# Interleaving pointwise blocks with single tap groups, and moving a Gram product behind the next tile's first taps

## The diff under test

The slot is cut in three (`thirds`), and on every engine a pointwise block follows one tap group in the first tile, two in the second. The Gram product of the first tile lies behind the first tap group of the second tile instead of in front of it. The Gram product of the second tile stays behind the slot's last block, which now has only one block between the last tap group and it. SyncE stores two blocks of the second slot before it loads the next tile, the third block after. The parts of the normalisation are placed anew between the blocks.

```diff
--- before.py
+++ after.py
@@ -275,6 +275,10 @@
                 return [v_unit(n, t, Q_SET[(n * NV + t) % 3], n % 2, n // 2) for n in made for t in range(NQ, NB)]
             return [q_unit(it * PER + EARLY_Q + i, t, Q_SET[t]) for t in range(NQ)]
 
+        def thirds(units):
+            n = -(-len(units) // 3)
+            return units[0:n], units[n:n + 1], units[n + 1:]
+
         def v_units(u, s):
             it = turn(u)
             last = isinstance(it, int) and it == MAIN - 1
@@ -509,13 +513,15 @@
                 final = late and it == ITERS - 1
                 store_y(b, q_slot(it, 0, late))
                 q_refill(b, u, 0, late, ahead)
+                first, second, third = thirds(q_slot(it, 1, late))
+                store_y(b, first + second)
                 if final:
                     sp.wait_ge(tile_full, 2 * BANKS_T + (b * TILES + TILES - 1) * BANKS_T)
                     settled(sp)
                     load_values(b, 0, 0, 1, 1)
                 else:
                     load_tile(b, it + 1, 0, rows_for(it, 0))
-                store_y(b, q_slot(it, 1, late))
+                store_y(b, third)
                 q_refill(b, u, 1, late, ahead)
                 if final:
                     load_values(b, 0, 1, 2, 2)
@@ -778,18 +784,25 @@
 
             def q_turn(b, u, late, rooted):
                 it = turn(u)
-                tile_high(b, it, 0, range(0, 3))
-                if rooted:
-                    root(b * 2 + 1, GROUPS)
-                step(b, q_slot(it, 0, late), b, q_norm(u, 0, late))
-                tile_high(b, it, 0, range(3, BANKS_T))
-                step(b, q_slot(it, 1, late), b, q_norm(u, 1, late))
-                tile_high(b, it, 1, range(0, BANKS_T))
+                for i in range(2):
+                    at = q_norm(u, i, late)
+                    for j, units in enumerate(thirds(q_slot(it, i, late))):
+                        tile_high(b, it, 0, range(i * 3 + j, i * 3 + j + 1))
+                        if rooted and i == 0 and j == 2:
+                            root(b * 2 + 1, GROUPS)
+                        y_high(b, units)
+                        if at and j < 2:
+                            normalise_hi(b, at, (range(0, 2), range(2, 3))[j])
                 if late and it == MAIN:
                     for t in range(NV):
                         act.wait_ge(y_stored[t], 16 + (b + 1) * LOADS * 16)
                         settled(act)
-                step(b, q_slot(it, 2, late), b, q_norm(u, 2, late))
+                at = q_norm(u, 2, late)
+                for j, units in enumerate(thirds(q_slot(it, 2, late))):
+                    tile_high(b, it, 1, range(2 * j, 2 * j + 2))
+                    y_high(b, units)
+                    if at and j < 2:
+                        normalise_hi(b, at, (range(0, 2), range(2, 3))[j])
 
             def values(b, it, s):
                 for q in range(BANKS_V):
@@ -1024,28 +1037,28 @@
 
             def q_turn(b, it, late, summed, opening, final):
                 pe.wait_ge(y2_loaded[0], (b * ITERS + it + 1) * 16)
-                qk_taps(b, it, 0, range(0, 3))
-                pe.wait_ge(y2_rest_loaded, (b * ITERS + it + 1) * 16)
-                settled(pe)
-                slot = q_slot(it, 0, late)
-                if summed:
-                    z_sums(b - 1)
-                    pointwise(b, slot[0:1])
-                    pe.wait_ge(zsum_read, 1 + b)
-                    settled(pe)
-                    pointwise(b, slot[1:])
-                else:
-                    pointwise(b, slot)
-                qk_taps(b, it, 0, range(3, BANKS_T))
-                pointwise(b, q_slot(it, 1, late))
+                for i in range(2):
+                    if i == 1:
+                        pe.wait_ge(y2_rest_loaded, (b * ITERS + it + 1) * 16)
+                        settled(pe)
+                    for j, units in enumerate(thirds(q_slot(it, i, late))):
+                        qk_taps(b, it, 0, range(i * 3 + j, i * 3 + j + 1))
+                        if summed and i == 0 and j == 1:
+                            z_sums(b - 1)
+                            pe.wait_ge(zsum_read, 1 + b)
+                            settled(pe)
+                        pointwise(b, units)
                 if opening:
                     pe.wait_ge(y_split, 3 + unit(b, EARLY_Q, 0))
                     settled(pe)
                     gram_edge(True)
-                gram_tile(b, it, 0, TOUT)
                 pe.wait_ge(y2_loaded[1], (b * ITERS + it + 1) * 16)
-                qk_taps(b, it, 1, range(0, BANKS_T))
-                pointwise(b, q_slot(it, 2, late))
+                for j, units in enumerate(thirds(q_slot(it, 2, late))):
+                    qk_taps(b, it, 1, range(2 * j, 2 * j + 1))
+                    if j == 0:
+                        gram_tile(b, it, 0, TOUT)
+                    qk_taps(b, it, 1, range(2 * j + 1, 2 * j + 2))
+                    pointwise(b, units)
                 gram_tile(b, it, 1, H - (TILES - 1) * TOUT if final else TOUT)
 
             def v_tile(b, it, s, owner, units):
@@ -1379,17 +1392,21 @@
 
             def q_turn(b, u, late, summed, ahead):
                 it = turn(u)
-                tile_low(b, it, 0, range(0, 3))
-                if summed:
-                    z_final(b - 1, b * 2, b * 2 + 1)
-                step(b, q_slot(it, 0, late), b, q_norm(u, 0, late))
-                q_stats(b, u, 0, late, ahead)
-                tile_low(b, it, 0, range(3, BANKS_T))
-                step(b, q_slot(it, 1, late), b, q_norm(u, 1, late))
-                q_stats(b, u, 1, late, ahead)
-                tile_low(b, it, 1, range(0, BANKS_T))
-                step(b, q_slot(it, 2, late), b, q_norm(u, 2, late))
-                q_stats(b, u, 2, late, ahead)
+                for i in range(3):
+                    at = q_norm(u, i, late)
+                    for j, units in enumerate(thirds(q_slot(it, i, late))):
+                        if i < 2:
+                            tile_low(b, it, 0, range(i * 3 + j, i * 3 + j + 1))
+                        else:
+                            tile_low(b, it, 1, range(2 * j, 2 * j + 2))
+                        if summed and i == 0 and j == 1:
+                            z_final(b - 1, b * 2, b * 2 + 1)
+                        if at and j == 0:
+                            normalise_scale(b, at)
+                        y_low(b, units)
+                        if at and j == 1:
+                            normalise_lo(b, at)
+                    q_stats(b, u, i, late, ahead)
 
             def v_tile(b, it, s, owner, units, quads=(), norm=None, final=False):
                 last_t, last_s = before(it, s)
```

## The program it belongs to

```python
# x: (8, 192, 128, 128) float32
def _L0_conv_ref(x, w_qkv, w_dw, temperature, w_proj):     # 4 heads of 48 channels
    qkv = jnp.einsum('bchw,oc->bohw', x, w_qkv)
    qkv = lax.conv_general_dilated(qkv, w_dw, (1, 1), 'SAME', feature_group_count=3 * c, ...)
    q, k, v = jnp.split(qkv, 3, axis=1)
    ...
    q = _l2norm(q)
    k = _l2norm(k)
    attn = jnp.einsum('bhcn,bhdn->bhcd', q, k) * temperature[None]
    attn = jax.nn.softmax(attn, axis=-1)
    out = jnp.einsum('bhcd,bhdn->bhcn', attn, v)
    ...
    return jnp.einsum('bchw,oc->bohw', out, w_proj)

x = x + _L0_conv_ref(_gn(x), L0_conv_w_qkv, L0_conv_w_dw, L0_conv_temperature, L0_conv_w_proj)
x = x + _L1_conv_ref(_gn(x), L1_conv_weights, L1_conv_bias)
```

## The kernel as it stood

| | |
|---|---|
| median of 3 runs | 5957.98 us (5955.64 to 5980.49) |
| profiled execution, its own time | 5974.93 us |
| its span | 5973.3 us |
| PE busy | 5170.1 us (87%) |
| DVE busy | 3755.0 us (63%) |
| ACT busy | 2913.6 us (49%) |
| POOL busy | 1678.5 us (28%) |
| mean granted TensorE clock | 0.952 |
| HBM traffic | 229 GB/s over the span |

### Its profile

The page is one execution under the profiler, slowest core; times in us unless marked ns, Lnnn a source line. Parts: engine busy times, 40 slices in busy tenths (PEclk is TensorE's granted clock), DMA queues, the critical chain, the costliest instruction groups (busy, mean ns, idle before and its releaser), DMA issues. The chain is left out here.

```text
span 5973.3 us, 264369 instructions
## 1 busy us (share of the span) xinstructions
PE 5170.1 (87%) x107186; PEld 4340.5 (73%) x107186; DVE 3755.0 (63%) x7968; ACT 2913.6 (49%) x6260; POOL 1678.5 (28%) x1682
## 2 busy tenths in 40 slices
PE   0799989888998899888989898989998899978887
PEld 0577767777777777776777677767777777867777
DVE  6665666566656766576656665666567665555655
ACT  0453445344544445344534453445444453467777
POOL 7102620064005600361017300740056003811111
PEclk9899999999999999999999999999999999988988
DMA  5898889887997899788978798889977996699998
GB/s 158 214 254 217 228 218 254 213 222 207 253 240 208 212 238 252 203 216 227 254 206 232 206 255 217 225 212 241 251 205 213 235 250 177 173 275 294 307 295 263
DMA packets 1677458, 1377.17 MB, mean 231 GB/s; under 512 B 1295776, under 2 KB 1474800, under 8 KB 1657200
## 3 DMA queue, kind: packets, MB, share of 16 engines
q1 hardware_dynamic: 1651184, 1266.80, 79.2%
q0 software_dynamic: 25600, 100.67, 5.9%
HBM read 819.34 MB, written 547.90 MB: 229 GB/s over the span
## 5 line engine op out<-in xcount | busy, mean ns | idle before, releaser
L895 PE MATMUL bank<-bands,space 128*128 128x48 f16 x76032 | 2120.0, 184 | 262.3 <-issue 170.3
L895 PEld LDWEIGHTS bank<-bands,space 128*128 128x128 f16 x76032 | 2058.9, 98 | 337.3 <-issue 203.5
L1233 DVE TENSOR_TENSOR space<-bank,space 128x512 f16<-128x512 f32 (+1 forms) x1280 | 810.3, 639 | 610.0 <-ACT space L719 606.4
L719 ACT ACTIVATE space<-bank 128x512 f16<-128x512 f32 (+1 forms) x1280 | 716.9, 560 | 824.8 <-PE bank L880 435.2
L735 ACT ACTIVATE rows_sp<-bank 128x384 f16<-128x384 f32 (+1 forms) x1056 | 497.6, 481 | 914.4 <-PE bank L895 910.2
L1248 DVE TENSOR_TENSOR rows_sp<-bank,rows_sp 128x384 f16<-128x384 f32 (+1 forms) x1056 | 556.4, 544 | 597.3 <-ACT rows_sp L735 590.1
L672 POOL MEMSET space<- 128x384 f32 x8 | 3.3, 418 | 2991.6 <-DVE m L1335 2991.6
L880 PE MATMUL bank<-xa_hi,w 128*128 (+1 forms) x2048 | 629.7, 389 | 100.3 <-DVE xb L1226 69.8
L1618 ACT ACTIVATE mixed_out<-bank,shift,t_sd 128x128 f32<-128x128 f32 x1536 | 556.6, 474 | 172.3 <-PE bank L1600 128.9
L880 PE MATMUL bank<-xb,w 128*128 (+1 forms) x2048 | 625.9, 388 | 3.5 <-issue 3.5
L955 PE MATMUL bank<-m,rows_sp 128*128 128x192 f16 x5120 | 590.1, 249 | 24.7 <-DVE space L1268 16.6
(11 more groups left out here) (154 smaller groups left out, 8438.8 us busy)
## 6 DMA issues: line engine op xcount, KB each, us to landing
y_scratch<-space SPq DMA_DIRECT2D x768, 288.0 KB, 7.6
space<-y_scratch SPq DMA_DIRECT2D x176, 864.0 KB, 6.6
space<-y_scratch SPq DMA_DIRECT2D x88, 1728.0 KB, 7.8
space<-yv_scratch SPq DMA_DIRECT2D x176, 864.0 KB, 4.6
stage<-in_x SPq DMA_DIRECT2D x480, 256.0 KB, 4.2
zin<-z_scratch SPq DMA_DIRECT2D x64, 1536.0 KB, 7.7
out<-mixed_out POOLq DMA_DIRECT2D x64, 1536.0 KB, 9.1
z_scratch<-space SPq DMA_DIRECT2D x168, 576.0 KB, 5.2
```

Source lines behind the costliest of these rows:

```text
L719: nc.scalar.activation(slab[:, :, 0, 1:1 + W], rows(bank[:, 0:nr * W]), ACT.Copy).then_inc(y_hi, 1)
L895: last = nc.tensor.matmul(bank[:, i * BAND:i * BAND + nr * TC], tile[:, g_in + i, dx:dx + W], bands[:, w_low, g_band + i, dx, 0:nr * TC], ...
L1233: nc.vector.tensor_tensor(slab[:, :, 1, 1:1 + W], rows(bank[:, 0:nr * W]), slab[:, :, 0, 1:1 + W], ALU.subtract).then_inc(y_split, 1)
```

## On the chip

The edit cost 2.2% of the run time.

The changed kernel took 6097.92 us (median of 4 runs, 6085.4 to 6099.9) against 5962.42 us before, a ratio of 1.0218 with a 95% interval of 1.0191 to 1.0245: 135 us slower.

The account below looks back on a forecast made before the run. It took TensorE as nearly full (28.92 of 30.40 us a turn), DMA share 1.00. Net 2.1 + 0.4 - 1.3 = 1.2 us in 72 turns, 86 us, less about 8: 5958 + 78 = 6036 us, range 5890 to 6110.

Parts of the forecast that it names:

- the gain of the last two turns of each image: Tap phase, the 16 late turns without normalisation: about 8 us off in all.
- the store wait: ScalarE must wait for the single slab's store, back about 7 us later, before copying first-tile tap groups 5 and 6.
- a single tap group of cover: First tile's Gram product needs group 6 with one tap group before it, so it waits about 2.1 us.
- bank wait: Tap phase, TensorE waiting for VectorE's late split of a tap bank: 1.3 us a turn, taken as hidden.
- 2.1 us ahead of the first Gram product: Tap phase, first tile: the Gram product waits for group 6, with split and normalise work in between.
- 0.4 us ahead of the second: Second tile's Gram product, now one block (1.1 us) behind the last tap group, waits some 0.4 us.
- The other side's case: Tap phase: evenly spaced stores land in 5 or 6 us, winning 0.7 us a turn, 5896 us; chance of faster 0.32.

## Looking back

### Why the prediction was right, and where it was short

The prediction was 6036 us, slower, within 5890 to 6110; measured were 6098 us against 5962 before. Direction and mechanism held, the size was too small: 78 us forecast, 135 measured. Two misses of opposite sign partly cancel in the total, so that it lies in the range is in part luck: the slow clock had no term (some 64 us over the 64 turns measured, the second to ninth of each image), and the gain of the last two turns of each image was put 29 us too low.

**The main cause.** In the changed order ScalarE takes its copies of the tap groups 5 and 6 behind the copies of the next slot's pointwise blocks, and the first of those waits until a store from the block's only staging slab has landed. TensorE's Gram product needs group 6 and waited 2.6 us a turn for it, where before it waited for nothing. Two runs show both halves of this. With SyncE issuing the slot's first two stores ahead of the tile load instead of behind it, and no other engine's order altered, that wait fell to 0.00 and the time to 5959 us, with a new wait of 1.15 us a turn for the later load. With ScalarE and VectorE taking the tap copies one place earlier, and SyncE's order as in the changed kernel, it fell to 0.12 and the time to 5860 us, 1.6% under the kernel before. There the store took as long as in the changed kernel, 8.1 us against 8.2 on average over the second to ninth turns of all images; only less stands behind the wait for it.

**Which part of the change.** The Gram move alone took 5968 us, ratio 0.9994 (0.9972 to 1.0015): no effect by itself. The interleaving alone took 6224 us. The prediction named the store wait ahead of the copies of groups 5 and 6, and a single tap group of cover for the Gram product; the full statement is that the interleaving brings the loss, and that moving the Gram product back by a tap group takes 126 us of it away (6224 to 6098 us). The interleaving moves the parts of the normalisation too, and no run moved those alone: how much they add to the wait is not shown.

**TensorE's wait, step by step.** For a turn with normalisation the prediction took 1.3 us of bank wait a turn away and put 2.1 us ahead of the first Gram product and 0.4 us ahead of the second, a net 1.2 us. The traces show idle time of taps and pointwise blocks falling from 1.65 to 0.22 us, and waits of 2.61 and 0.42 us: a net 1.6 us. The second wait came out as forecast. The first was 0.5 us longer. The prediction gave its 2.1 us without parts, so the 0.5 us can't be put to one of them. What the trace shows is a chain of 5.4 to 5.5 us in every such turn, from ScalarE's getting past the store to the Gram product (2267.69 to 2273.20 us in one of them): copies of two blocks and two tap groups, ScalarE's part of the normalisation, two subtractions of 0.69 us for it on VectorE, and the split. The cover, on the other hand, is more than the one tap group that the prediction names: the slot's last block (from 2268.86 us) and a tap group (from 2269.94) lie between group 6 and the Gram product.

**What failed: the clock.** The prediction's sum had no term for it. A turn grew by 2.60 us, of which waits are 1.6; the other 1.0 us is longer busy time, for the most part TensorE at half clock after the longer wait: 2.35 us a turn in such stretches instead of 0.64. In one turn of the trace the Gram product after the wait took 2.91 us instead of 2.16 and the next tap group 2.12 instead of 1.37, together 1.5 us lost in 3.4 us at half clock; at that price the 1.71 us more are an estimated 0.75 us, and where the rest of the 1.0 us comes from is not shown. Filling the wait with 38 matmuls of zeros brought these stretches down to 0.05 us and the time to 6032 us, though filler and rest of the wait together (2.30 and 0.55 us a turn) held the Gram product up for longer than the 2.61 us had: the slow clock costs by itself, here about 1.0 us a turn (33.27 to 32.28 us).

**What failed: the late turns.** The prediction gave the 16 turns without normalisation a gain of 8 us in all. They went from 31.95 to 29.61 us each, 37 us in all; their idle time ahead of the taps fell from 3.1 to 1.6 us and the half clock from 6.6 to 2.5. The expected benefit of the smoother order is real there, and it is hidden by the loss in the other turns. The parts add up: over the 64 turns measured, 64 times 2.60 is 166 us, less 37 us is 129 us, which is what the eight tap phases grew by between an image's first and last second-tile Gram product (2474 to 2603 us). The first turn of each image lies outside that count.

**The other side's case.** It was that evenly spaced stores would land in 5 to 6 us and that ScalarE would hardly wait. The median from issue to landing did fall, from 7.6 to 4.9 us over all 768 stores. But the three stores that matter still followed the tile load and took 7.4, 6.5 and 5.2 us in a turn of the trace; the first, for which ScalarE waits, took 8.2 us on average. A median over all stores does not speak for those on the critical chain. In the run with two stores in front of the load those two landed after 2.9 us on average and the third, behind the load, after 7.4.

**The DMA engines.** A DMA share of 1.00 in the kernel before looked like a floor under any gain. It is none: with the tap copies one place earlier a turn took 29.78 us on average instead of 30.67, and one of them reads (us, busy time of PE, PEld, DVE, ACT and POOL, clock, DMA share, GB/s):

```profile
2204.39:2233.71 29.32, 28.85 (x669) 23.02 (x669) 19.14 (x33) 16.07 (x31) 0.00 (x0) 1.00 1.01 266
```

Averaged over the 64 turns, the same 7.7 to 7.8 MB a turn moved at 261 GB/s with a share of 0.99, where the kernel before had 252 GB/s with 1.00.

### What to carry to other kernels

When work is interleaved more finely, look in each engine's queue for what now stands behind a wait that used to be last. Here the wait for a store that releases a staging slab cost the Gram product 0.00 us a turn behind the copies that it needs, in the kernel before, and 2.61 us ahead of two of them, with 5.4 to 5.5 us from the end of that wait to the product. Interleave the producer if it helps, but let the engines that empty the banks run one group ahead of the wait (5860 us here against 6098), and issue small stores that someone waits for in front of a large load (two of 288 KB landed 2.9 us after their issue in front of a load of 1.7 MB, the third, behind it, after 7.4). Price a new TensorE wait above its length where the trace shows the clock falling after it: 2.61 us a turn went here with 1.71 us more at half clock, an estimated 0.75 us.

### What the runs showed of the hardware that was not expected

The time at half clock was out of proportion to the wait before it: first Gram waits of 2.61 us a turn went with 2.35 us at half clock, 3.79 us with 4.48, and 0.55 us, behind filler matmuls, with 0.05. Nor does the length of one wait decide: in the changed kernel the clock fell to half after a wait of 1.9 us (at 2273 us of the trace) and stayed full after waits of 2.2 and 2.1 us (at 2306 and 2338). Nor does a total of idle time: the kernel with two stores ahead of the load idled 1.57 us a turn in two places and had 0.21 us at half clock.

The DMA share of a stretch was no measure of how much the DMA engines could move: it stood at 1.00 with 247 GB/s in one turn of the kernel before and at 1.01 with 266 GB/s in one turn with the tap copies one place earlier.
